# Row order of the packed query and key tiles in an attention kernel: slot by slot, or every sixth row

### Which function is being tuned?

```python
q = hidden_states @ Wq                     # (16, 256, 320)
k_text, v_text = text @ Wk, text @ Wv      # 77 tokens
logits = einsum('bhqd,bhkd->bhqk', q_h, k_h) * scale
text_out = softmax(logits) @ v_h
scores = einsum('bhqd,bhkd->bhqk', q_h, ip_k_h) * scale      # 43 tokens
text_probs = softmax(einsum('bqc,bkc->bqk', q, k_text) * scale)
sem = einsum('bqc,bnc->bqn', einsum('bqk,bkc->bqc', text_probs, text), ip) * scale
ip_out = (softmax(scores + 0.5 * sem) * spatial_mask) @ ip_v_h
out = (text_out + ip_out) @ Wout + bout + residual
```

### What does the change do?

The six slots of a packed tile are no longer six blocks of 16 rows: slot s takes rows s, s+6, s+12, ... s+90. The three places that write these rows are changed alike, for queries and keys, and the products that contract over all 96 rows stay as they are.

```diff
             def pack_keys(p, c):
                 need(sp, k_low, 3 * (p // 2) + c + 1)
                 for s in range(SLOTS):
-                    sp.dma_start(kpack[p % 2][D * s:D * (s + 1), 8 * c:8 * c + 8, :],
+                    sp.dma_start(kpack[p % 2][s:R_QK:SLOTS, 8 * c:8 * c + 8, :],
                                  kp01[:, c, K_PART[s], TOK2 * p:TOK2 * (p + 1)]).then_inc(d_kp[c], 16)
 
             def pack_queries(p, c, slots=range(SLOTS)):
                 need(sp, q_low, 3 * p + c + 1)
                 for s in slots:
-                    rows = slice(D * s, D * (s + 1))
+                    rows = slice(s, R_QK, SLOTS)
...
                 for s in slots:
                     for e in range(2):
-                        act.dma_start(kpack[p % 2][D * s:D * (s + 1), 16:20, TOK * e:TOK * (e + 1)],
+                        act.dma_start(kpack[p % 2][s:R_QK:SLOTS, 16:20, TOK * e:TOK * (e + 1)],
```

### What did one profiled run look like?

How to read it: one execution, slowest core, us unless ns; L and a number is a source line. 1 busy time by engine, 2 the same in 40 slices (tenths; PEclk the granted TensorE clock), 3 DMA queues, 4 the chain that set the end, 5 groups by cost and what they waited for, 6 DMA issues and landing times.

```text
span 466.2 us, 11046 instructions
## 1 busy us (share of the span) xinstructions
PE 414.0 (89%) x4488; PEld 264.8 (57%) x4488; DVE 195.7 (42%) x357; ACT 200.5 (43%) x373; POOL 124.7 (27%) x131
## 2 busy tenths in 40 slices
PE   7889999999899769986999799979988986987984
PEld 2789697776465356645654565456535653544542
DVE  0223342223367136723573466246644573471211
ACT  1424432222457235723473456244744552555460
POOL 0314331000200380117020803080317032323225
PEclk9999999999999979997999899989999997999999
DMA  8999584443519943994299449945993898235123
GB/s 304 317 230 133 146 132 80 179 163 134 144 42 205 154 103 72 223 170 144 63 226 179 143 83 222 187 117 97 236 190 90 122 181 174 72 104 187 46 103 135
DMA packets 65541, 70.30 MB, mean 151 GB/s; under 512 B 27010, under 2 KB 53794, under 8 KB 65354
## 3 DMA queue, kind: packets, MB, share of 16 engines
q1 hardware_dynamic: 48500, 46.95, 48.9%
q10 hardware_dynamic: 16992, 22.66, 17.2%
HBM read 25.01 MB, written 10.16 MB: 75 GB/s over the span
## 4 chain that ended last, share of the span: by engine, by line
PE 60%; DMA 11%; SPq 10%; POOL 5%; issue 4%; DVE 4%; ACT 3%; ACTq 2%; POOLq 0%; DVEq 0%
DMA space<-space 11%; PE SQ L468 7%; PE PJ L552 6%; PE ST L495 5%; PE NZ L515 5%; PE NU L530 5%; SPq L240 4%; PE PJ L425 4%; SPq L232 4%; PE ST L501 4%; PE NU L410 4%; PE NZ L410 4%; PE ST L367 3%; PE SQ L472 2%; PE PJ L333 2%
## 5 line engine op out<-in xcount | busy, mean ns | idle before, releaser
L895 DVE TENSOR_REDUCE m_neg<-SQ 128x8 f32<-128x616 f32 (+1 forms) x160 | 97.5, 651 | 82.5 <-PE SQ L472 82.3
L752 ACT ACTIVATE space<-ST 120x512 f32<-120x512 f32 x160 | 86.6, 594 | 58.0 <-PE ST L501 57.5
L1004 POOL TENSOR_TENSOR space<-space,mask_sb 128x512 f32<-128x512 f32 (+1 forms) x24 | 26.2, 1092 | 228.0 <-DMA space<-space 228.0
L495 PE MATMUL ST<-qpack,kpack 101*128 101x256 bf16 x320 | 49.8, 276 | 14.8 <-issue 12.3
L468 PEld LDWEIGHTS SQ<-kpack,qpack 96*128 96x128 bf16 x640 | 42.2, 99 | 33.4 <-issue 19.9
L468 PE MATMUL SQ<-kpack,qpack 96*128 96x120 bf16 x640 | 55.3, 220 | 4.6 <-DVE m_neg L895 4.2
L848 DVE SCALAR_TENSOR_TENSOR q_rest<-PJ,q 128x512 f32<-128x512 f32 (+1 forms) x24 | 14.3, 602 | 71.6 <-ACT q L713 54.5
L515 PE MATMUL NZ<-space,cfs 120*32 120x256 f32 x640 | 41.7, 380 | 2.1 <-ACT space L752 2.1
L495 PEld LDWEIGHTS ST<-qpack,kpack 101*128 101x128 bf16 x320 | 28.2, 99 | 26.1 <-issue 17.5
L530 PE MATMUL NU<-space,v_sb 120*32 120x256 f32 x640 | 41.7, 380 | 0.0
L552 PE MATMUL PJ<-wout_sb,space 64*128 64x320 f32 x280 | 41.5, 439 | 0.0
(11 more groups left out here) (73 smaller groups left out, 517.8 us busy)
## 6 DMA issues: line engine op xcount, KB each, us to landing
qpack<-q SPq DMA_DIRECT2D x96, 128.0 KB, 5.3
space<-space SPq DMA_DIRECT2D x32, 256.0 KB, 6.7
kpack<-kp SPq DMA_DIRECT2D x96, 60.0 KB, 3.3
xT_sb<-xT ACTq DMA_DIRECT2D x7, 768.0 KB, 7.0
space<-xr SPq DMA_DIRECT2D x8, 640.0 KB, 4.0
out<-space SPq DMA_DIRECT2D x7, 640.0 KB, 9.3
v_sb<-vt_d ACTq DMA_DIRECT2D x16, 192.5 KB
qpack<-q SPq DMA_DIRECT2D x96, 32.0 KB, 4.9
```

The source lines that it names most:

```text
L495: pe.matmul(ST[u][:, S * j:S * (j + 1)], kflat[p % 2][:, at:at + P], qpack[p % 2][:, h, S * u:S * (u + 1)], start=(j == 0), stop=False, sk ...
L752: act.activation(pt[s % 4][u], ST[u][0:TOK, :], ACT.Exp).then_inc(exped, 1)
L895: done = dve.tensor_reduce(there, b[:, :, :, t0:t1], AX_X, ALU.max, negate=True)
```

### How fast was the old version?

| | |
|---|---|
| time, median of 3 runs | 470.89 us (469.28 to 475.09) |
| profiled execution | 469.18 us, span 466.2 us |
| TensorE matmul busy | 414.0 us (89%) |
| VectorE, ScalarE, GpSimd busy | 195.7, 200.5, 124.7 us |
| mean granted TensorE clock | 0.969 of full |
| DMA | 65,541 packets, 70.30 MB, mean 151 GB/s |

### What was predicted before the run?

TensorE was taken to bound the kernel, busy 414.0 of 466.2 us. Of 15 us of chain two thirds were counted: 10 us off 470.9, or 461 us, with 446 to 473 us in 8 of 10 cases.

### Faster or slower?

Run time went down by 4.5%.

The changed kernel takes 448.00 us (444.76 to 450.09) against 470.08 us for the kernel before beside it: a ratio of 0.9554, with a 95% interval of 0.9454 to 0.9655. Ratios leave out disturbed executions and medians do not, so the two can differ by a fraction of a per cent, or by more than one where several executions of a kernel were disturbed.

A forecast was written before the change was run, and what follows sets the result against it.

The forecast's parts named there:

- The cause: In packing transfers: 16 neighbouring rows reach four ports, spread rows many more, so transfers collide less and drain sooner.
- The path: Regrouping transfer, queued behind the packing, lands after about 6.7 us instead of 9.23: 2.5 us for each pair.
- The share of it that reaches TensorE: Of 15 us of chain over some six pairs, two thirds counted, 10 us, because issuing stays and other waits take over.
- The second wait: First score products of a pair: 12.3 us in 7 waits, read as rows of maxima and semantic scores queued behind packing.
- The other side: Cost per packet holds engines, or spread writes hit input loads: landing stays or grows 1 us per pair, 471 to 477.

### Why was the prediction right in direction and cause, and short in size?

**The cause: collisions among the rows that a transfer writes.** Shown. The prediction was that the engines collide on neighbouring rows and that spread rows drain sooner. In a kernel that only makes transfers, a transfer of 512 KB into 16 neighbouring rows took 6.60 us a round, and 4.30 to 4.35 us into rows 2, 4, 6 or 8 apart. With 8 rows, a step of 4 took 3.70 us and a step of 16 took 4.23 us, so it is the number of rows per group of four that counts (rows 32 apart falling together), and not the distance. The Trainium skill ("DMA: Bandwidth & Descriptors", section "Why a DMA increments its semaphore by 16 and not by 1") says that the number of engines is the largest count up to 16 that divides the slowest dimension of both sides. By that, each of the 16 engines writes one row of a slot, four of them into one group before. No row here names the engine of a packet, but the transfers into 16, 8 and 4 rows had 16, 8 and 4 small packets each beside the data, which fits. In the kernel, the time that a packet takes on SyncE's queue, which carries the packing, fell from 75 to 56 ns, with the same packets and bytes. With the slots laid on every second row of 32, so that two written rows share a group instead of four, the kernel took 454.8 us, 15.7 us of the change's 22.1 us.

**The path: the regrouping of the attention result lands sooner.** This is the main cause of the measured gain: the wait that ends with it fell from 13.6 to 3.5 us. GpSimd has to mask and add the regrouped result before it works on the next pair's query parts, and the next text logits wait for those. The chain of waits before shows it (start us, us, what), with the wait's end at 217.09 us:

```profile
200.99 11.10 DMA space<-space
...
212.16 1.28 POOL space L1004
...
214.77 1.12 POOL q L991
...
215.98 0.44 DVE q_rest L848
...
217.09 3.28 PE PJ L425 x48
```

That chain goes through five such landings, of 9.2 to 11.1 us; the chain of the kernel after has one of them left, of 5.47 us. The unnamed wait of the first score products stands in the chain before only where there are no further logits to wait for, for the last pair of batches but one, just before the product at 391.06 us:

```profile
386.44 4.62 issue
```

So the other waits of that kind can account for little of the gain, and this one for some 4.6 us of the 20.8 us by which the span fell (an estimate from the chain).

The regrouping transfer is issued behind the key and query packing of heads 8 to 15. From its issue to GpSimd's mask it took 10.87 us on average before and 5.65 us after. Over seven traced kernels, with the new row order for none, some or all of the heads, TensorE's idle time falls with this landing in every step, from 52.2 us at 10.87 us to 36.2 us at 5.65 us. That the packing right ahead of the transfer weighs most is shown at equal bytes: with the new row order for heads 8 to 15 alone, two fifths of the packed bytes, the kernel took 452.8 us against 470.4 us, a gain of 17.6 us out of the change's 22.1 us. The same bytes in heads 0 to 7, issued earlier, brought 5.2 us, though the time of the packets on SyncE's queue was nearly the same in both (197 and 200 us). Heads 16 to 19, issued behind the transfer, brought nothing (469.3 us).

**The size was too small, in the landing and by a term left out.** The prediction let the regrouping transfer fall by 2.5 us a pair, from 9.23 us to its median of 6.7 us; the fall was 10.87 - 5.65 = 5.2 us. That median was itself taken in the old, crowded queue, and was no floor: the median of all these transfers went from 6.7 to 4.3 us. Over six pairs, which the prediction had at 15 us, the landings shortened by 30.8 us together. The share of it that reaches TensorE, two thirds in the prediction, was if anything too high: the idle time fell by 16.0 us, about half. The rest of the 20.8 us by which the span fell is 4.8 us of TensorE's busy time, which the prediction left out. So the prediction had the gain in the landings at half of what it was, and its high share made good a part of that. The predicted 461 us was 13 us over the measured 448.0 us, inside the range of 446 to 473 us.

**The granted clock was not in the sum.** After a stretch in which TensorE waited 3.26 us for the query remainders, the profile before shows the clock at half, the 1.2 GHz level, while the text logits run (windows: us, PE, PEld, DVE, ACT, POOL, PEclk, DMA share, GB/s):

```profile
217.00:222.00 5.00, 4.91 (x80) 4.72 (x81) 1.20 (x4) 0.83 (x2) 4.92 (x7) 0.50 0.05 12
```

In the kernel after, the same logits of the same pair follow their predecessors without a gap, at 2.4 GHz:

```profile
209.00:213.00 4.00, 4.00 (x96) 3.40 (x94) 2.18 (x5) 1.67 (x4) 2.77 (x4) 1.00 0.38 69
```

The 48 products of line 425 took 3.28 us before and 1.80 us after, by the chain of waits above and that of the kernel after:

```profile
209.97 1.80 PE PJ L425 x48
```

Over the kernel TensorE's busy time fell by 4.8 us, with the mean granted clock going from 0.969 to 0.980. Busy time times clock is 414.0 x 0.969 = 401.2 us before and 409.2 x 0.980 = 401.0 us after, so the clock by itself gives about the whole fall (an estimate from these two executions; no run holds the clock fixed). A removed wait was here worth more than its own length.

**The second wait was read half rightly.** The prediction put the unnamed 12.3 us of waiting at the first score products of a pair down to the rows of maxima and semantic scores, queued behind the packing. It is not the semantic row. The packing of heads 16 to 19, which stands ahead of that row in SyncE's queue, left the wait at 14.0 us when it alone had the new order. And before the product that began at 209.54 us, after 1.48 us without work, SyncE had issued that pair's semantic row at 164.65 us. The packing of heads 8 to 15 alone in the new order took the wait to 2.7 us, that of heads 0 to 7 alone to 6.2 us. In the kernel's code this product waits for the semantic row, the maxima's row, constants, padding and the exponentials of the pair before. Constants and padding are written once at the start, and the exponentials had ended by 198.7 us. The maxima's row is what is left. That row is not queued behind the packing: ScalarE issues it on a queue of its own, and it shares the engines with the packing of heads 8 to 15. Its issue (start us, us, engine, line) was 10.4 us before the product:

```profile
199.15 0.68 ACTq L746 DMA_DIRECT2D qpack<-mT_sb  x1
```

After, issued at 196.95 us, it made nobody wait, and the product began at 205.85 us. The profile gives no landing for this transfer, so that it is the one is argued by elimination, and only the effect of the chunks is shown.

**The other side did not come.** The strongest way to no gain was that engines are held by a cost per packet, or that the spread writes collide with the input loads. Packets under 512 bytes were as many as before (27,010), the time per packet fell all the same, and the median input load landed in 4.7 us instead of 7.0 us.

**What stays open.** Heads 0 to 7 and 16 to 19 together gave a ratio of 0.970 (0.960 to 0.980), and heads 0 to 7 alone 0.987 (0.981 to 0.992). Why the third chunk should add something there and nothing alone wasn't tried further; the intervals miss each other by 0.001, while the executions overlap (453.8 to 464.1 us and 459.4 to 469.3 us). By the ratios the form without heads 8 to 15 has two thirds of the change's gain, and the form with them alone 0.85 of it (0.962): the gains of the chunks are not a plain sum, and by their times these two forms cannot be told apart (0.9595 to 0.9804 and 0.9549 to 0.9693). That heads 8 to 15 weigh more rests on the comparison at equal bytes and on the traces. Whether every sixth row is truly quicker in the kernel than every second row of 32 (448.0 against 454.8 us) is not settled either.

### What carries over to other kernels?

When a transfer writes few rows of a tile, look at which rows they are. Here 16 neighbours cost half as much time again as 16 rows that were two or more apart, and since the order of contracted rows is free as long as both operands agree, the cure cost nothing. Judge its worth by what is queued behind such transfers, in the same queue and in others that share the engines: the same bytes were worth 17.6 us right ahead of a transfer that TensorE's work hung on, 5.2 us one step earlier, and half as many brought nothing behind it.

### What did the runs show of the hardware that was not expected?

- Neighbouring blocks of 16 rows reach different groups, and yet a burst of 18 such transfers, one block after the other, went at 113 GB/s only, with the engines full (share 0.99). The same bytes and packets went at 172 GB/s into every sixth row, at a share of 0.62, where the issue sets the pace. So the blocks did not gain from lying beside one another.
- Two written rows to a group are already slower than one: with 8 rows 4.23 us against 3.70 us, with 4 rows 4.00 us against 3.30 us. A transfer of 4 neighbouring rows of 32 KB each (128 KB) took 6.43 us, nearly what 16 such rows took (512 KB, 6.60 us).
- An engine share near 1 did not mean that bytes were moving at their best: with the same packets and bytes, the packing's queue took 48.9% of the engines' span of 466.2 us before and 37.9% of 445.4 us after.
